# Graph units: the places of the maxima pieces read from a table, and the operand row half not used last goes first

## The edit

In units whose rounds number 74, the slot of each piece is taken from a table of 86 entries; in the one unit with fewer rounds the pieces still go at an even pace. Several slots hold no piece and five hold two. Further, TensorE's program remembers which row half the last score or maxima matmul used, and the two matmuls of a score round, or the blocks of a piece, are issued in the order that begins with the other half. A context step or other work clears that memory. The wait for the rows of maxima moves from the score function to the round. What is computed, the number of matmuls and their shapes stay the same.

```diff
--- before.py
+++ after.py
@@ -1338,13 +1338,20 @@
         GROUP_ROUND = {BASE[u] + r: (S + 1) // KB - 1 for u in range(UNITS) for r in range(len(ROUND[u]))
                        for S in steps_at(u, r) if S % KB == KB - 1}
 
+        PIECE_SLOT = (2, 2, 4, 6, 9, 10, 12, 14, 16, 19, 19, 21, 24, 25, 26, 27, 29, 31, 32, 33, 35, 37,
+                      38, 40, 42, 43, 45, 46, 48, 50, 50, 53, 54, 56, 58, 59, 61, 63, 64, 67, 68, 69, 70, 72,
+                      73, 77, 77, 78, 81, 83, 84, 86, 89, 90, 92, 94, 95, 98, 99, 101, 103, 104, 105, 108, 108, 111,
+                      112, 113, 116, 117, 119, 120, 121, 124, 125, 129, 130, 132, 133, 136, 137, 140, 141, 143, 144, 146)
+        SLOTS_INNER = 2 * (NS // 2 + len(PLAN))
+
         def pieces_at(u, r, half):
 
             if u == LAST:
                 return []
-            todo = [(u + 1, p) for p in range(NM)]
             k, n = 2 * r + half, 2 * len(ROUND[u])
-            return todo[len(todo) * k // n:len(todo) * (k + 1) // n]
+            if n == SLOTS_INNER:
+                return [(u + 1, p) for p, at in enumerate(PIECE_SLOT) if at == k]
+            return [(u + 1, p) for p in range(NM * k // n, NM * (k + 1) // n)]
 
         def bank(u, r):
             first = BASE[u] % 2
@@ -1482,6 +1489,16 @@
                                         start=True, stop=True)
                     ins.then_inc(v_ready, 1)
 
+                last_rows = [None]
+
+                def in_turn(rows):
+
+                    order = list(range(len(rows)))
+                    if rows[0] == last_rows[0]:
+                        order.reverse()
+                    last_rows[0] = rows[order[-1]]
+                    return order
+
                 def maxima(w, p):
 
                     if p % HALF_M == 0:
@@ -1489,7 +1506,7 @@
                     if w > 1 or p >= 2:
                         pe.wait_ge(mx_done, NM * (w - 1) + p - 1)
                     at = sum(SIZES[:p])
-                    for k in range(SIZES[p]):
+                    for k in in_turn([(at + k) % 2 for k in range(SIZES[p])]):
                         pair, qb, kc, odd = (at + k) // (BLOCKS // 2), (at + k) // 4 % KB, (at + k) // 2 % 2, (at + k) % 2
                         rows = slice(P // 2 * odd, P // 2 * odd + MROW_B)
                         ins = pe.matmul((psP, psX)[p % 2][:, CHUNK * k:CHUNK * k + CHUNK],
@@ -1502,11 +1519,9 @@
                     pe.transpose(to[0:PIECES, 0:P], mx[:, PIECES * q:PIECES * q + PIECES], sid[:]).then_inc(mt_ready, 1)
 
                 def score(u, n, to):
-                    if n % (NS // 2) == 0:
-                        pe.wait_ge(mrow[n // (NS // 2)], MROWS_B * (u + 1))
                     h, qc, kb = QUAD * (n // (NS // 2)) + n % QUAD, n // QUAD // KB % NCHUNK, n // QUAD % KB
                     rows = slice(P // 2 * (h % 2), P // 2 * (h % 2) + KROWS_B)
-                    return pe.matmul(to, ks[u % 2][rows, h // 2, P * kb:P * kb + P],
+                    return pe.matmul(to[:, CHUNK * (n % 2):CHUNK * (n % 2) + CHUNK], ks[u % 2][rows, h // 2, P * kb:P * kb + P],
                                      qs[u % 2][rows, h // 2, CHUNK * qc:CHUNK * qc + CHUNK], start=True, stop=True)
 
                 def bank_free(u, r):
@@ -1559,9 +1574,14 @@
                             maxima(*m)
                         bank_free(u, r)
                         to = bank(u, r)
+                        if kind != "score":
+                            last_rows[0] = None
                         if kind == "score":
-                            score(w, k, to[:, 0:CHUNK])
-                            score(w, k + 1, to[:, CHUNK:TOK]).then_inc(s_ready, 1)
+                            if k % (NS // 2) == 0:
+                                pe.wait_ge(mrow[k // (NS // 2)], MROWS_B * (w + 1))
+                            for e in in_turn((0, 1)):
+                                ins = score(w, k + e, to)
+                            ins.then_inc(s_ready, 1)
                         elif kind == "turn":
                             turn_maxima(w, k, to)
                         elif kind == "values":
```

## The computation

```python
for c in range(6):                          # nodes of the graph, each over batch 4
    q = ew[c, 0] * (nodes[in_q] @ We[eq] + be[eq])
    k = ew[c, 1] * (nodes[in_k] @ We[ek] + be[ek])
    v = ew[c, 2] * (nodes[in_v] @ We[ev] + be[ev])
    o = _mha(q, k, v, Wq[c], Wk[c], Wv[c], Wo[c])   # 8 heads of 16, softmax over 1024 keys
    nodes[c] = act_w[c] * o + q
out = _layernorm(nodes[5], ln_g, ln_b)
```

## Baseline

| what | value |
|---|---|
| time, median of 3 runs | 3091.87 us (3087.36 to 3099.3) |
| profiled execution, its own time | 3096.45 us |
| its span | 3094.2 us |
| granted TensorE clock, mean over the span | 0.975 of full |
| TensorE busy | 2865.4 us (93%) |
| VectorE busy | 2384.7 us (77%) |
| ScalarE busy | 2158.1 us (70%) |
| GpSimd busy | 383.0 us (12%) |
| a maximum over a piece of two blocks (VectorE, 989 times) | 1206 ns |
| a maximum over a piece of one block (VectorE, 989 times) | 685 ns |
| an exponential over two scores (ScalarE, 1516 times) | 1025 ns |

### One profiled run, no edit

How to read it: one execution, slowest core, us unless ns; L and a number is a source line. 1 busy time by engine, 2 the same in 40 slices (tenths; PEclk the granted TensorE clock), 3 DMA queues, 4 the chain that set the end, 5 groups by cost and what they waited for, 6 DMA issues and landing times. The chain is left out here.

```text
span 3094.2 us, 48974 instructions
## 1 busy us (share of the span) xinstructions
PE 2865.4 (93%) x18943; PEld 1278.6 (41%) x18943; DVE 2384.7 (77%) x2964; ACT 2158.1 (70%) x2739; POOL 383.0 (12%) x328
## 2 busy tenths in 40 slices
PE   7899999998699999999999999999999999999994
PEld 5566665654333333333333333333333333333321
DVE  6656566566788888888888888888888888888843
ACT  3455556554377777777777777777777778777782
POOL 0000000000011111011111011111011111011114
PEclk7899999999699999999999999999999999999996
DMA  6100000013434444444444444444434344445202
GB/s 144 37 8 15 15 12 12 7 61 68 91 86 91 106 102 77 104 99 91 103 106 75 105 94 96 101 107 74 103 82 111 96 111 76 100 85 110 51 22 90
DMA packets 146989, 241.57 MB, mean 78 GB/s; under 512 B 56834, under 2 KB 97174, under 8 KB 143430
## 3 DMA queue, kind: packets, MB, share of 16 engines
q1 hardware_dynamic: 146758, 238.46, 34.8%
HBM read 163.58 MB, written 72.03 MB: 76 GB/s over the span
## 5 line engine op out<-in xcount | busy, mean ns | idle before, releaser
L1638 ACT ACTIVATE pt_b<-ps_max 128x1024 f32<-128x1024 f32 x1516 | 1491.7, 1025 | 364.3 <-PE ps_max L1509 360.2
L1663 DVE TENSOR_REDUCE mx_b<-ps_pair 128x2 f32<-128x1024 f32 (+1 forms) x989 | 1192.9, 1206 | 166.6 <-PE ps_pair L1495 158.1
L1544 PE MATMUL ps_ctx<-pt_b,vs 128*32 128x512 f32 x6144 | 819.8, 606 | 3.8 <-ACT c_b L1627 3.5
L1663 DVE TENSOR_REDUCE mx_b<-ps_misc 128x1 f32<-128x512 f32 x989 | 677.3, 685 | 144.9 <-PE ps_misc L1495 126.7
L1509 PE MATMUL ps_max<-qs,ks 50*128 50x512 f32 x3032 | 779.8, 436 | 1.4 <-ACT part L1595 0.9
L1495 PE MATMUL ps_pair<-ks,qs 48*128 48x512 f32 x1955 | 512.3, 458 | 84.8 <-DVE mx_b L1663 84.6
L1509 PEld LDWEIGHTS ps_max<-qs,ks 50*128 50x128 f32 x3032 | 353.2, 186 | 344.0 <-ACT pt_b L1638 254.0
L1495 PE MATMUL ps_misc<-ks,qs 48*128 48x512 f32 x989 | 441.9, 447 | 7.0 <-DVE mx_b L1663 0.3
L1495 PEld LDWEIGHTS ps_pair<-ks,qs 48*128 48x128 f32 x1955 | 207.5, 184 | 363.1 <-DVE mx_b L1663 333.0
L930 ACT ACTIVATE pt<-ps_max,cb 128x512 f32<-128x512 f32 x340 | 214.9, 686 | 179.7 <-PE ps_max L657 117.1
L1495 PEld LDWEIGHTS ps_misc<-ks,qs 48*128 48x128 f32 x989 | 183.2, 185 | 333.1 <-DVE mx_b L1663 252.8
(11 more groups left out here) (199 smaller groups left out, 2204.8 us busy)
## 6 DMA issues: line engine op xcount, KB each, us to landing
partd<-part SPq DMA_DIRECT2D x22, 2048.0 KB, 9.1
qs<-partd SPq DMA_DIRECT2D x288, 128.0 KB, 5.6
ks<-partd SPq DMA_DIRECT2D x288, 128.0 KB, 6.6
xv<-node SPq DMA_DIRECT2D x26, 512.0 KB, 5.5
xf<-node SPq DMA_DIRECT2D x24, 512.0 KB, 4.6
node<-nt_b SPq DMA_DIRECT2D x48, 256.0 KB, 2.1
rec_b<-invd SPq DMA_DIRECT2D x368, 32.0 KB, 1.8
xq<-node SPq DMA_DIRECT2D x22, 512.0 KB, 3.8
```

The costliest lines, as they stand in the source:

```text
L1544: ins = pe.matmul(psO[SLOT * i:SLOT * i + SLOT, :], vs[u % 2][:, kb, QUAD * (s // HALF_STEPS) + i], pt[:, (QUAD * S + i) % ENTRIES], start ...
L1638: act.activation(pt[:, e:e + 2].rearrange("p k n -> p (k n)"), at[:], ACT.Exp, scale=SCALE_B).then_inc(exp_done, 1)
L1663: nc.vector.tensor_reduce(mx2[:, at:at + n], (psP, psX)[p % 2][:, 0:CHUNK * n].rearrange("p (h n) -> p h n", h=n), AX.X, ALU.max).then_inc ...
```

## A guess before measuring

TensorE was taken to bound the graph unit, with mutual waits on VectorE. Table 4 us plus alternation 0.7 us, 4.7 us in each of 22 units, 103 us, less ScalarE waits, about 95 us: 2997 us, range 2940 to 3070.

## On the chip

Faster: a run takes 2.2% less time than it did.

The changed kernel takes 3026.75 us in the median of four runs (3024.43 to 3036.6), beside 3094.71 us of the kernel before on the same chip. The ratio is 0.978, with a 95% interval of 0.977 to 0.980: 68 us less. The profiled run has a span of 3022.9 us.

The account below looks back on a forecast made before the run.

Parts of the forecast that it names:

- TensorE bounds the unit, but not by its own work alone: Graph units of 93.00 us: TensorE busy 89.05 us, VectorE 79.19, ScalarE 72.57; TensorE and VectorE wait for each other by turns.
- The slow step is TensorE waiting for VectorE, seen as a single piece that starts late: Context steps: 2.70 us instead of 2.14 where a single piece stands last and starts late; some 3 us per unit.
- The table takes away 4 of these 6.6 us: Graph units: the table removes most of TensorE's idle time and late starts, an estimated 4 of 6.6 us per unit.
- Alternating the row halves gives 0.7 us per unit: Score and maxima matmuls in graph units: alternating row halves lets neighbours overlap, about 0.7 us per unit.
- Some of the gain returns to waits on ScalarE, 8 us: The 22 units using the table: new waits on ScalarE cut the 103 us gain to about 95 us.
- The other side: a table fixed by place makes the waits grow: Pairs land where exponentials or maxima are late; waits of 3.6 us per unit grow by half, 3131 us; chance slower 0.07.

## Afterwards

### Why the forecast held, and where its sizes were off

(A context step multiplies the probabilities of four scores with the values; one follows every second score round. A piece is one or two blocks of 128 x 512 scores of the next unit, whose row maxima VectorE takes; two buffers hold the pieces, so a third must wait for the first.)

The main cause of the 68 us, of which it explains some 62: the table takes third pieces out of context steps that hold nothing but scores and maxima pieces, where VectorE cannot keep up, and puts them where other work gives it time. A step with two pieces takes 2.14 us, without a listed idle stretch of TensorE, and still 2.13 us where the maxima are cut to 32 columns; VectorE's full maxima for it take about 1.9 us (1206 + 685 ns). A step with three pieces has four or five blocks. VectorE needs 2.6 us (685 + 1206 + 685) or 3.1 us (1206 + 685 + 1206) for them, TensorE waits for a buffer, and the step takes 2.70 or 3.25 us. An inner unit of the kernel before has four steps of the one sort and two of the other; with the table it has two and one, as the order of the program gives them, and in 1000 us of the traces 64 such steps became 36. Two steps at 0.56 us and one at 1.11 us are 2.2 us per unit. The ten steps of a unit with other work in them became shorter too, from 4.15 to 4.09 us in the mean, although by the order of the program they now hold 58 blocks in place of 54: TensorE's idle stretches in them, as the timelines list them, fell from 0.24 to 0.04 us each. That makes 0.6 us more, together 2.8 us. Over 22 units this is 62 us, and with the table alone the graph's context steps took 61.5 us less from first to last. In the two profiled runs of the kernel before and the changed one, 7.1 of the 71.3 us between the spans lie ahead of the first context step, in work that is alike in both.

That it is VectorE's time, and not the places as such, is shown by shortening the maximum. With 32 of 512 columns read (191 ns in place of 685 for a single block) the even pace took 2950.87 us and the table alone 2955.88 us: the 56 us that lie between them with full maxima are gone.

The forecast, point by point:

- *TensorE bounds the unit, but not by its own work alone.* Right. With the maxima of the kernel before cut to 32 columns the mean distance of context steps fell from 2.908 to 2.718 us, 6.1 us per unit of 32 steps. The forecast had put what TensorE loses to late maxima at 6.6 us per unit, from 3.6 us of visible idle time and 3 us hidden in the busy time. That the 3 us came near is in part luck: they were one step in six at 0.56 us, where a unit has four such steps and two of 3.25 us.
- *The slow step is TensorE waiting for VectorE, seen as a single piece that starts late.* Right. The weight load of the late piece started 0.05 us after the maximum of the piece two before it had ended.
- *The table takes away 4 of these 6.6 us.* The direction was right and the size was not: it was 2.8 us (61.5 us over 22 units). Half of the slow steps remain, three of six per unit, still of 2.70 and 3.25 us. Which steps the table keeps at three pieces could have been counted from the table itself; the forecast took a share without a count.
- *Alternating the row halves gives 0.7 us per unit.* This step failed. With the alternation alone the kernel took 3098.44 us against 3092.8 us of the kernel before, ratio 1.001 (1.000 to 1.002). With the table, 3.0 us lie between the profiled runs of the graph with and without it, 0.1 us per unit, and without the table the graph was 2.8 us longer; each is a difference of two single runs, of some 0.1%. By the order of the program the change cuts the places where a matmul follows one of its own row half from 53 to 4 per inner unit, or 7 with the even pace. So such neighbours cost next to nothing on this path: with the even pace steps of seven matmuls took 2.14 us with the old order and with the alternating one, and with the table 2.13 us with either. The Trainium skill, page "TensorE: Matmul & The Clock Gate", section "The mechanism", says that a weight load overlaps with matmuls in flight only when the row group differs; no run here shows a gain from that.
- *Some of the gain returns to waits on ScalarE, 8 us.* Not shown. TensorE's weight loads waited less for the exponentials after the change than before, 56.5 us against 110.3 us in 1000 us, though most of such waits hide behind running matmuls.
- *The other side: a table fixed by place makes the waits grow.* It did not happen. The visible wait of TensorE for maxima fell from 38.8 to 10.8 us in 1000 us. The waits of its weight loads for maxima did grow, from 273.4 to 317.9 us in 1000 us, but behind matmuls that were running: TensorE's whole idle time there fell from 42.2 to 15.9 us.

The forecast of 2997 us stands 30 us under the 3026.75 us measured, inside its range of 2940 to 3070 us. The two sizes explain it but for a few us: 1.2 us too much per unit for the table (26 us in 22 units) and 0.7 us for the alternation (15 us), less the 8 us given back that were not seen.

### What to carry to other kernels

Where two engines share a ring of two buffers, count the work of the consumer in each step of the producer, not the mean over the stage: VectorE was busy 85% of a unit, and yet six steps of 32 were as long as its work in them. Work for the consumer belongs where the producer has something else to do, and most of the gain can be counted beforehand from the order of the program and the step times (here 2.2 of 2.8 us per unit). To learn whether a wait or the order itself costs the time, shorten the consumer's instruction until it cannot matter, in both versions, and see whether the difference between them goes.

### What the runs showed of the hardware

A maximum of a sixteenth of the columns did not take a sixteenth of the time: 685, 420 and 191 ns for 512, 256 and 32 columns from PSUM, so some 160 ns do not depend on the columns (191 ns less 32 times the 1.04 ns per column between 256 and 512). The Trainium skill, page "VectorE: DVE Perf Modes", section "The TRN2 errata — SBUF-src ops pay a fixed extra latency per instruction", gives 120 cycles and one per element at 0.96 GHz for a PSUM source. By it an estimate is 658, 392 and 158 ns; the trace agrees but for some 30 ns in each.

Two runs can differ by 10 us before the part that was changed begins: the first context step came at 826.8 us in the profiled run of the changed kernel and at 837.3 us in that of the table alone. From 40 to 70 us TensorE was busy 29.9 of 30 us in the run with the table alone, and the granted clock stayed at 0.50, that is 1.2 GHz; in the run of the changed kernel, with the same program there, it was 1.00 (2.4 GHz) from 50 to 60 us, the 10 us before having been 94% busy at a mean of 0.72. The rows, of the table alone first (window, TensorE's busy us and instructions, granted clock, DMA share, GB/s):

```profile
40.00:50.00 10.00, 9.95 (x49) 0.50 1.15 209
50.00:60.00 10.00, 10.00 (x50) 0.50 1.15 209
60.00:70.00 10.00, 9.95 (x51) 0.50 0.25 47
```

```profile
40.00:50.00 10.00, 9.40 (x59) 0.72 1.15 207
50.00:60.00 10.00, 9.06 (x81) 1.00 1.15 212
60.00:70.00 10.00, 9.35 (x57) 0.63 0.21 49
```

The mean clock of the first 100 us was 0.69 with the table alone and 0.83 with the changed kernel. So a difference of 10 us between two versions has to be read from the stage that was changed, and not from the total. Why the clock rose in the one run and not in the other stays open.
